# Reordered early engine queues in a fused perceiver block, with identity multiplications on TensorE before the first data

### What does this kernel compute?

```python
xn = layer_norm(ctx_1024, g1, b1)          # 4 x 1024 x 256
ln_lat = layer_norm(_layernorm(x), g2, b2) # 4 x 64 x 256
q = ln_lat @ Wq                            # inner width 1024
k, v = split(concatenate([xn, ln_lat], axis=1) @ Wkv)
weight = einsum('bhld,bhnd->bhln', q * scale, k * scale)
weight = where(full_mask, weight, neg)     # padded context tokens
out = einsum('bhln,bhnd->bhld', softmax(weight), v)
x = x + out @ Wout
x = x + cosine_attention_and_mlp(_layernorm(x))
x = x + mixture_of_experts(_layernorm(x))
```

### Which lines change?

The context loads follow the weights in SyncE's queue at once, each behind the read of its own start, and the value weight comes before the masks; the small vectors are loaded from ScalarE's queue. The small vectors of the later stages are turned in step 3 (`turn_small`), and `g1` and `b1` are turned with `g2` and `b2`. Half of the turned latents is evacuated by VectorE. Each batch's context is turned between the latents' key chunks; two key chunks of batch 0 are ahead of the first scores, two follow in step 0, and the first scores wait for the queries' evacuation and their own keys. The low half of the value weight is made on VectorE, and GpSimd clears its pads before the context's roots. In each step the attended values come before the projections, and the first output projection comes before the last step's turns. TensorE multiplies the identity by itself (`spin`) six times before the mask, seven times before the latents and four times before the queries, into a bank that nothing reads.

```diff
-    G_COL, G_LAT, G_SMALL = 0, 1, 4
-    G_Q = (2, 3, 5, 6)
-    PRO_BANK = (0, 1, 2, 3, 6, 4, 5)
+    G_COL, G_LAT = 0, 1
+    G_Q = (2, 3, 4, 5)
+    PRO_BANK = (0, 1, 2, 3, 6, 7)
+    LAT_BANK = (1, 4)
+    TURN_BANK = (2, 3, 6, 7)
+    SMALL_STEP = 3
     PRO = len(PRO_BANK)
...
-    PROJ = [("k", "lat", g) for g in range(QUADS)] + [("k", 0, g) for g in range(QUADS)]
+    PROJ = [("k", "lat", g) for g in range(QUADS)] + [("k", 0, 0), ("k", 0, 1)]
+    AHEAD = len(PROJ)
...
     FILL = (
-        (("v", "lat", (0, 0)), ("v", 0, (0, 0)), ("v", 0, (1, 0))),
+        (("k", 0, 2), ("k", 0, 3), ("v", "lat", (0, 0))),
+        (("v", 0, (0, 0)), ("v", 0, (1, 0))),
         (("v", "lat", (0, 1)), ("v", 0, (0, 1))),
-        (("v", 0, (1, 1)), ("k", 1, 0)),
+        (("k", 1, 0), ("v", 0, (1, 1))),
         (("k", 1, 1), ("k", 1, 2)),
-        (("k", 1, 3), ("v", 1, (0, 0))),
-        (("v", 1, (1, 0)), ("v", 1, (0, 1))),
-        (("v", 1, (1, 1)), ("k", 2, 0)),
+        (("v", 1, (0, 0)), ("v", 1, (1, 0))),
+        (("k", 1, 3), ("v", 1, (0, 1))),
+        (("k", 2, 0), ("v", 1, (1, 1))),
         (("k", 2, 1), ("k", 2, 2)),
-        (("k", 2, 3), ("v", "lat", (1, 0))),
-        (("v", 2, (0, 0)), ("v", 2, (1, 0))),
-        (("v", "lat", (1, 1)), ("v", 2, (0, 1))),
-        (("v", 2, (1, 1)), ("k", 3, 0)),
+        (("v", "lat", (1, 0)), ("v", 2, (0, 0)), ("v", 2, (1, 0))),
+        (("k", 2, 3), ("v", 2, (0, 1))),
+        (("k", 3, 0), ("v", "lat", (1, 1)), ("v", 2, (1, 1))),
         (("k", 3, 1), ("k", 3, 2)),
-        (("k", 3, 3), ("v", 3, (0, 0))),
-        (("v", 3, (1, 0)), ("v", 3, (0, 1))),
+        (("v", 3, (0, 0)), ("v", 3, (1, 0))),
+        (("k", 3, 3), ("v", 3, (0, 1))),
         (("v", 3, (1, 1)),),
...
-            for at, name in ((0, "L0_xattn_g2"), (DT, "L0_xattn_b2")):
-                sp.dma_start(gb2_rows[at:at + DT, :], t[name].rearrange("(t p) -> t p", p=P)).then_inc(ld_cols2, 16)
             for n in range(2):
                 half = slice(n * INNER // 2, (n + 1) * INNER // 2)
                 sp.dma_start(Wq[:, :, half], t["L0_xattn_Wq"][:, half].rearrange("(t p) n -> p t n", p=P)).then_inc(ld_wq[n], 16)
                 sp.dma_start(Wk[:, :, half], t["L0_xattn_Wkv"][:, half].rearrange("(t p) n -> p t n", p=P)).then_inc(ld_wk[n], 16)
-            sp.dma_start(vec_rows[V_EB1:V_MB1, :], t["L0_ffn_b1"].rearrange("e (t p) -> (e t) p", p=P)).then_inc(ld_vec, 16)
-            for at, name in ((V_MB1, "L0_attn_b1"), (V_LN1W, "L0_attn_ln1_w"), (V_LN1B, "L0_attn_ln1_b"),
-                             (V_LN2W, "L0_attn_ln2_w"), (V_LN2B, "L0_attn_ln2_b"), (V_G1, "L0_xattn_g1"),
-                             (V_B1, "L0_xattn_b1")):
-                n = t[name].shape[0] // P
-                sp.dma_start(vec_rows[at:at + n, :], t[name].rearrange("(t p) -> t p", p=P)).then_inc(ld_vec, 16)
-            for at, name in ((0, "L0_attn_W_Q"), (NH, "L0_attn_W_K")):
-                sp.dma_start(qkg_rows[at:at + NH, :], t[name].rearrange("i d a -> i (d a)")).then_inc(ld_qkg, 16)
-            sp.dma_start(qkg_rows[2 * NH:NQKG, :], t["L0_ffn_w_gate"]).then_inc(ld_qkg, 16)
-
-            def load_context(to, tiles, mask_to, starts):
-                for b in range(B):
-
-                    tokens = bass.ds(starts[b], tiles * P)
-                    sp.dma_start(to[:, b, 0:tiles, :],
-                                 t["ctx_1024"][b, tokens, :].rearrange("(p t) d -> p t d", t=tiles)).then_inc(ld_ctx[b], 16)
-                for b in range(B):
-                    tokens = bass.ds(starts[b], tiles * P)
-                    sp.dma_start(mask_to[:, b, 0:tiles * P],
-                                 t["mask_BxS2_bk0"][b:b + 1, tokens].broadcast_to([P, tiles * P])).then_inc(ld_mask, 16)
...
             sp.wait_ge(plan_ready, 1)
-            starts = [sp.value_load(plan[0:1, b:b + 1], min_val=0, max_val=N - WINDOW) for b in range(B)]
             with sp.If(sp.value_load(plan[0:1, B:B + 1], min_val=0, max_val=1) == 1):
-                load_context(keys, ST, mask_u8, starts)
+                starts = []
+                for b in range(B):
+                    starts.append(sp.value_load(plan[0:1, b:b + 1], min_val=0, max_val=N - WINDOW))
+                    load_tokens(keys, b, ST, starts[b])
                 load_values_weight()
+                for b in range(B):
+                    load_mask(mask_u8, b, ST, starts[b])
                 load_outputs_weight()
...
-                root(0)
-                root(1)
-                high_keys(0)
-                root(2)
-                high_keys(1)
-                root(3)
-
-                pool.wait_ge(pro_act, PRO)
                 for b in range(B):
                     zeros = slice(0, L) if b % 2 else slice(WINDOW, KEYS)
                     link(pool.memset(neg_mask[:, b, zeros], 0.0))
                     pads = slice(0, L) if e else slice(KEYS, WIDE)
                     link(pool.memset(p_sb[:, e, :, pads], 0.0))
                 pool.sem_inc(pad_ready, 1)
+                for b in range(B):
+                    root(b)
+                high_keys(0)
+                high_keys(1)
...
-                for n in range(2):
-                    half = slice(n * INNER // 2, (n + 1) * INNER // 2)
-                    pool.wait_ge(wv_high, n + 1)
-                    pool.tensor_tensor(Wv_low[:, :, half], Wv[:, :, half], Wv_high[:, :, half], ALU.subtract).then_inc(wv_low, 1)
...
+            def spin(times):
+
+                for _ in range(times):
+                    pe.matmul(bank[5][:, 0:P], ident[:], ident[:], start=True, stop=True)
+
             pe.wait_ge(ident_ready, 1)
+            spin(6)
             pe.wait_ge(kept_ready, 1)
             for k in range(2):
                 last = pe.transpose(bank[7][0:1, k * P:(k + 1) * P], kept[:, k:k + 1], ident[:])
             last.then_inc(window_ready, 1)
-            pe.wait_ge(ld_cols2, 32)
-            pe.transpose(bank[PRO_BANK[G_COL]][:, 0:2 * DT], gb2_rows[:], ident[0:2 * DT, 0:2 * DT]).then_inc(pro_done, 1)
+            pe.wait_ge(ld_cols2, 64)
+            pe.transpose(bank[PRO_BANK[G_COL]][:, 0:4 * DT], gb_rows[:], ident[0:4 * DT, 0:4 * DT]).then_inc(pro_done, 1)
+            spin(7)
             pe.wait_ge(z_lat_ready, 1)
             for d in range(DT):
                 for tt in range(TT):
-                    last = pe.transpose(bank[PRO_BANK[G_LAT]][:, d * TOK + tt * P:d * TOK + (tt + 1) * P],
+                    last = pe.transpose(bank[LAT_BANK[d]][:, tt * P:(tt + 1) * P],
                                         z_lat[:, tt, d * P:(d + 1) * P], ident[:])
             last.then_inc(pro_done, 1)
                                          start=(d == 0), stop=(d == DT - 1))
                 last.then_inc(pro_done, 1)
+            spin(4)
             pe.wait_ge(pro_act, G_LAT + 1)
-            queries(0)
-            queries(1)
-            pe.wait_ge(ld_vec, 16 * 8)
-            pe.wait_ge(ld_qkg, 16 * 3)
-            for d in range(DT):
-                pe.transpose(bank[PRO_BANK[G_SMALL]][:, d * NQKG:(d + 1) * NQKG], qkg_rows[:, d * P:(d + 1) * P], ident[0:NQKG, 0:NQKG])
-            pe.transpose(bank[PRO_BANK[G_SMALL]][:, P:P + NV], vec_rows[:], ident[0:NV, 0:NV]).then_inc(pro_done, 1)
-            queries(2)
-            queries(3)
+            pe.wait_ge(lat_half, 1)
+            for n in range(QUADS):
+                queries(n)
+
+            def turn_small():
+                pe.wait_ge(ld_vec, 16 * 6)
+                pe.wait_ge(ld_qkg, 16 * 3)
+                for d in range(DT):
+                    pe.transpose(bank[7][:, d * NQKG:(d + 1) * NQKG], qkg_rows[:, d * P:(d + 1) * P], ident[0:NQKG, 0:NQKG])
+                pe.transpose(bank[7][:, P:P + NV], vec_rows[:], ident[0:NV, 0:NV]).then_inc(small_turned, 1)
...
                 def turn_context(b):
                     pe.wait_ge(ctx_z, b + 1)
+                    pe.wait_ge(pro_act, G_Q[b] + 1)
                     for d in range(DT):
                         for j in range(ST):
-                            last = pe.transpose(bank[b][:, (d * ST + j) * P:(d * ST + j + 1) * P], keys[:, b, j, d * P:(d + 1) * P], ident[:])
...
                     if q == 0:
-                        pe.wait_ge(x_split, B + 1)
+                        pe.wait_ge(pro_act, PRO)
...
                         pe.wait_ge(pad_ready, 1)
+                        pe.wait_ge(xt_affine, 2)
...
-                    if i == 0:
-                        wait(pe, attn_ready, b - 1)
+                    if q == 0:
+                        pe.wait_ge(xt_affine, 3)
+                    elif q == QUADS:
+                        pe.wait_ge(small_read, 1)
+                    elif i == 0:
+                        pe.wait_ge(attn_ready, b - 1)
...
-                n = QUADS
-                for c in range(n):
-                    project(c)
-                turn_context(0)
-                for c in range(n, 2 * n):
-                    project(c)
-                    if c - n < B - 1:
```

(149 more changed lines are left out.)

14 lines of the change are left out of this document (7 added, 7 removed).

### Where does the old version spend its time?

One profiled execution on the slowest core, in us unless ns is written; L12 is line 12 of the kernel. 1 busy time (PEld: TensorE's weight loads), 2 busy tenths in 40 slices (PEclk: granted clock), 3 DMA queues, 4 the chain that ended last, 5 costly groups with the idle time before them and its releaser, 6 DMA issues.

```text
span 269.0 us, 5131 instructions
## 1 busy us (share of the span) xinstructions
PE 241.4 (90%) x1920; PEld 204.6 (76%) x1920; DVE 138.6 (52%) x368; ACT 109.2 (41%) x248; POOL 61.2 (23%) x90
## 2 busy tenths in 40 slices
PE   1799654999999999898889959999999999999994
PEld 0579642777768777775776559799998999999993
DVE  4451336663562476235523898421346767766651
ACT  2243651114423332332105000346853785766850
POOL 3230368263344334433312000141100000000000
PEclk9999985899999999999999997999999999999998
DMA  5677000000000000029405131345007587768401
GB/s 160 222 234 256 2 1 1 0 2 1 2 2 0 2 0 4 0 66 251 155 9 158 15 141 30 128 155 160 0 7 259 205 264 216 266 219 289 156 1 44
DMA packets 20861, 27.48 MB, mean 102 GB/s; under 512 B 5464, under 2 KB 16480, under 8 KB 20832
## 3 DMA queue, kind: packets, MB, share of 16 engines
q1 hardware_dynamic: 20832, 27.10, 31.5%
HBM read 26.84 MB, written 0.26 MB: 101 GB/s over the span
## 4 chain that ended last, share of the span: by engine, by line
PE 81%; DVE 9%; issue 3%; POOL 3%; ACT 2%; DMA 1%; DVEq 0%; SPq 0%; POOLq 0%
PE bank L712 11%; PE bank L703 10%; PE bank L1061 9%; PE bank L1111 8%; PE bank L757 5%; PE bank L740 4%; PE bank L727 4%; PE bank L654 4%; PE bank L1004 3%; PE bank L671 3%; PE bank L1031 3%; DVE kv L1700 3%; PE bank L1038 3%; PE bank L1011 3%; PE bank L1092 2%
## 5 line engine op out<-in xcount | busy, mean ns | idle before, releaser
L573 POOL TENSOR_SCALAR p_sb<-p_sb,rrec 128x320 f32<-128x320 f32 x32 | 34.3, 1083 | 51.5 <-DVE rrec L1532 51.5
L1229 ACT ACTIVATE p_sb<-s_sb,nmax_s 128x320 f32<-128x320 f32 x32 | 17.7, 555 | 44.8 <-DVE nmax_s L1518 44.8
L1061 PE MATMUL bank<-xg,eW 128*128 128x128 f32 x224 | 26.3, 275 | 0.0
L1061 PEld LDWEIGHTS bank<-xg,eW 128*128 128x128 f32 x224 | 25.6, 192 | 0.3 <-DVE spread L1796 0.3
L1518 DVE CUSTOM_DVE_ANT_0 s_sb<-bank,neg_mask 128x320 f32<-128x320 f32 x32 | 14.4, 488 | 20.2 <-PE bank L727 20.1
L1386 ACT ACTIVATE hT<-bank,vec_cols 128x128 f32<-128x128 f32 x56 | 18.4, 364 | 13.7 <-PE bank L1061 12.0
L703 PE MATMUL bank<-xT_high,Wk_high 128*128 128x256 f32 x80 | 17.6, 302 | 3.4 <-issue 2.7
L1543 DVE COPY v_ctx<-bank 128x512 f32<-128x512 f32 x16 | 11.1, 692 | 17.6 <-PE bank L712 17.6
L1816 DVE TENSOR_TENSOR eW_low<-eW,eW_high 128x2048 fp32r<-128x2048 f32 x7 | 16.0, 2292 | 6.6 <-ACT eW_high L1394 6.6
L1219 ACT ACTIVATE kT<-bank 128x512 f32<-128x512 f32 x16 | 9.6, 598 | 19.6 <-PE bank L703 19.6
L727 PE MATMUL bank<-kT,qT 64*64 64x320 f32 x128 | 12.9, 474 | 5.0 <-DVE xT_low L1494 4.3
(11 more groups left out here) (216 smaller groups left out, 491.9 us busy)
## 6 DMA issues: line engine op xcount, KB each, us to landing
eW<-in_L_ffn_W SPq DMA_DIRECT2D x16, 1024.0 KB, 5.3
aW<-in_L_attn_W SPq DMA_DIRECT2D x2, 1024.0 KB, 5.3
Wq<-in_L_xattn_Wq SPq DMA_DIRECT2D x2, 512.0 KB, 5.3
Wk<-in_L_xattn_Wkv SPq DMA_DIRECT2D x2, 512.0 KB, 6.4
keys<-in_ctx SPq DMA_DIRECT2D x4, 256.0 KB, 3.1
Wv<-in_L_xattn_Wkv SPq DMA_DIRECT2D x1, 1024.0 KB, 6.9
Wout<-in_L_xattn_Wout SPq DMA_DIRECT2D x1, 1024.0 KB, 8.8
aWV<-in_L_attn_W_V SPq DMA_DIRECT2D x2, 512.0 KB, 5.6
```

Of the source, the lines that this page charges most:

```text
L573: pool.tensor_scalar(here, here, rrec[:, j:j + 1], None, ALU.mult).then_inc(p_scaled, 1)
L1061: last = pe.matmul(bank[f % 4][:, 0:tokens], eW1[k][:, d, f * P:(f + 1) * P], tokens_in[:, d, :], start=(d == 0), stop=(d == DT - 1))
L1229: act.activation(p_sb[:, b % 2, j, data_cols(b)], s_sb[:, j, :], ACT.Exp, bias=nmax_s[:, j:j + 1], scale=-1.0, accum_out=rsum[:, n:n + 1]) ...
```

### What were the times without the change?

| what | value |
| --- | --- |
| time, median of 3 runs | 270.02 us (269.86 to 270.68) |
| the profiled execution's own time | 270.78 us |
| its span | 269.0 us |
| mean granted TensorE clock | 0.971 |
| TensorE matmul busy | 241.4 us, 90% of the span |
| VectorE, ScalarE, GpSimd busy | 138.6, 109.2, 61.2 us |
| chain that ended last, by engine | PE 81%, DVE 9%, issue 3%, POOL 3%, ACT 2%, DMA 1% |

### What was predicted before the run?

TensorE was taken as the bound from 44 us to 123 us, mostly waiting before. Gains of 8.0, 2.0, 2.5 and 2.5 us less 1 us of new waits gave net 14 us: 256.0 us expected, range 252.0 to 261.5 us.

### Did it help?

Run time went down by 6.4%.

The changed kernel takes 254.01 us (median; four executions, 251.13 to 255.50 us) against 270.35 us before: the ratio is 0.936, with a 95% interval of 0.928 to 0.944. The profiled execution took 254.22 us, with a span of 252.5 us against 269.0 us.

The account below looks back on a forecast made before the run.

Parts of the forecast that it names:

- Earlier first scores arrive at the end almost in full: TensorE, busy 78.88 of 79.60 us from 44 to 123 us, passes nearly all of an earlier first score multiplication to the end.
- Idle time removed: TensorE before the first scores: 2.6 us from 27, 3.5 us from 36 and 1.9 us from 42 us, 8.0 us gained.
- The half clock: TensorE from 42 to 48 us, at clock 0.50: half of its 4.10 busy us, 2.0 us gained.
- Warm queries: Queries at the start: identity multiplications hold the clock up before them, 2.5 us gained.
- Small savings: Latent evacuation halves side by side, fewer short waits ahead of key projections, earlier output projection: 2.5 us gained together, estimated.
- New waits: For the key evacuation ahead of the first scores and the split chain on VectorE: 1 us lost, estimated.
- the strongest counter-case: In sixteen steps, attention ahead of projections: TensorE waits 1 us more each, 16 us against 14 gained, 272 us; slower 0.03.

### Why was the prediction right, and which of its terms were mis-sized?

**The main cause.** The kernel became 16.3 us faster, where 14 us were forecast. Most of it comes from the order in which the engines take the context: TensorE used to run out of work before the first score multiplication, and no longer does. One kernel put back three things at once and kept the earlier loads and the identity multiplications: the context turned between the key chunks of batch 0 instead of those of the latents (TensorE and ScalarE), the later statistics behind the first splits with the value weight split on GpSimd (VectorE and GpSimd), and the first scores' wait for all four batches' splits. It took 265.18 us: 11.2 us of the gain were gone. Alone, the old turning order cost 6.0 us, and the old split order 2.4 us. Issuing the context loads 2.9 us later cost 0.3 us, leaving the multiplications out 0.9 us.

All of these prices but the last are uncertain by about 2 us. In the profiles of the kernels with one or both old orders and of the one with late loads the queries start at 8.9 us, in the changed kernel's at 11.27 us. Against a kernel with the new order whose queries start at 9.07 us, and which takes 251.96 us, the old turning order costs 8.0 us, the old split order 4.5 us, all three edits together 13.2 us, and late loads 2.3 us. By the first set of prices the two orders seem to cost more together than in sum, by the second they nearly add up; what the wait for all four batches costs by itself wasn't tried.

With both orders back 5.2 us of gain stayed. There the queries ended at 16.03 us against 19.77 us before, and the first scores started at 40.67 against 43.90 us, which is 3.2 us of it. Another 1.9 us arise from the first scores to the first turned row behind the attention, 96.48 us there against 98.40 us before. The order inside the steps and the earlier output projection act in that stretch; how they divide it wasn't tried.

**Earlier first scores arrive at the end almost in full: right in the profiled pair.** They moved from 43.90 to 28.84 us, 15.1 us. Two key chunks, 3.07 us, moved behind them, and as much came back in the steps, so that the first turned row behind the attention is 15.1 us earlier again (142.30 to 127.19 us).

**Idle time removed, forecast as 8.0 us: a little low.** Ahead of the first scores the kernel before lost 0.7, 2.7, 2.1 and 4.3 us in four waits between the queries and the scores, 9.8 us together; the changed kernel waits there for nothing. The forecast took three windows from 27 us on, which left out the 0.7 us at 20 us and 1.0 of the 2.1 us. Besides the 4.3 us for the splits these are the waits before (total us, times, longest):

```profile
PE bank L703 <- issue: 2.7, 1, 2.7
PE bank L680 <- DVE keys L1426: 2.1, 1, 2.1
...
PE bank L703 <- ACT qT L1176: 0.7, 1, 0.7
```

Two readings behind this term were off. TensorE doesn't mostly wait before the first scores: it is busy for 26.41 of 43.90 us. And 4.3 us isn't its longest single wait, which is the 4.5 us at the program's start for the mask's reduction.

Later in the attention four short waits of the kernel before, 0.7, 0.9, 0.2 and 0.5 us, are gone as well.

**The half clock, forecast as 2.0 us: a little low.** Before, the first scores took 1.34 us against 0.70 us in the chain, and the first three value chunks 5.98 us against 4.32 us, 2.3 us together; the last records of the key chunk ahead, 0.63 us a pair against 0.40 us, add to it. The granted clock was 0.50 (1.2 GHz) after the idle time there and is 1.00 now.

**Warm queries, forecast as 2.5 us: this term was mis-sized.** Seventeen multiplications of the identity, in three groups, were to bring the clock up before the queries. The forecast left out that they stand in front of the work. The queries did run at full speed, 7.07 us. But the second group of multiplications ran at half speed and held the latents, ready at 7.35 us, back to 8.88 us; the queries ended 0.17 us earlier than in the kernel without the multiplications (18.34 against 18.51 us), and the medians differ by 0.9 us, within the spread of either. With two multiplications moved ahead of a 0.5 us idle, the second group sped up midway, the queries started at 9.07 us, and the kernel took 251.96 us, 2.9 us less than without any. So the 2.5 us are to be had, but the change as made mostly didn't have them.

**Small savings, put at 2.5 us together without a row: not shown in this size.** These were the latents' evacuation in two halves side by side, fewer short waits ahead of the key chunks, and the earlier output projection; no run put one back alone. The rows show that the queries' wait for the evacuation is 0.76 us without the multiplications against 1.11 us before. The 0.7 us ahead of the first key chunk and the 0.5 us for the last step's probabilities, both counted above, are gone.

**New waits, forecast as 1 us: none where they were looked for.** They were looked for at the key evacuation ahead of the first scores and in VectorE's chain of splits. TensorE waits for nothing from 5.5 us to the end of the sixteen steps, so the strongest counter-case, 1 us more of waiting for the softmax in every step, didn't come up. One new wait came later: behind the attention VectorE stood still for 4.63 us and TensorE waited 1.79 us for the normalised rows (0.15 us before). In these rows of the timeline of the changed kernel "issue" says that the profile shows nothing that held it:

```profile
124.64 0.42 DVE L1698 TENSOR_TENSOR x<-bank,x_tok 128x256 f32<-128x256 f32 x1 [4.63 <-issue]
...
127.19 0.44 PE L921 MATMUL bank<-ident,z_sb 128*128 128x128 f32 x2 [1.79 <-DVE z_sb L1442]
```

In the six variants the same stop was 2.15 to 2.85 us, and TensorE waited at most 0.59 us there. What it is stays open.

**Not in the prediction:** 1.6 us of the difference between the two profiles arise in the self attention, which the change doesn't touch. There the time from the first turned row to the first hidden layer of the multilayer perceptron was 31.26 us before (142.30 to 173.56 us) and 29.64 us after (127.19 to 156.83 us). In both kernels TensorE waits 3.1 us for VectorE there; in the profiled execution before the clock then fell, in the one after it didn't. In the six variants' profiles the 32 records behind that wait took 3.84 to 6.78 us (5.47 us before, 3.84 us after), so the new order doesn't settle whether the clock falls there, and these 1.6 us are likely luck of the profiled pair. First the window of before, then that of after:

```profile
162.00:166.00 4.00, 4.00 (x24) 3.98 (x24) 3.17 (x6) 0.00 (x0) 0.00 (x0) 0.65 0.00 0
```

```profile
147.00:151.00 4.00, 4.00 (x29) 3.77 (x29) 3.96 (x7) 0.00 (x0) 0.00 (x0) 1.00 0.10 30
```

So the profiled pair's 16.5 us are 15.1 us of early work and 1.6 us of clock, less 0.2 us elsewhere. Of the 15.1 us the rows named here account for about 14: 9.8 and 2.3 us of waits, 2.3 us of half clock and 1.4 us of earlier queries (18.34 against 19.77 us), less 1.6 us for the new wait. The forecast of 14 us net came close in part by luck: the idle time and the half clock came out larger than forecast, the warm queries and the small savings smaller.

### What carries over to other kernels?

Before the first full step, follow what each piece of input needs from every engine in turn, and let the engine that bounds the later stage do work that depends on nothing while those chains run; here the order, with the first scores' wait, was worth 11 to 13 us and the earlier loads 0.3 to 2.3 us. Price a variant against a kernel whose start ran the same way, as a chance gain at the start can hide a cost behind it. When TensorE stands idle there, price what the half clock costs afterwards as well as the idle time. Multiplications that only keep TensorE busy stand in its queue ahead of real work: they should end when the data arrives, and leave no idle time among them.

### What did the runs show of the hardware?

**VectorE and GpSimd held each other up.** In the kernel before, a split of 128x512 on VectorE, two tensors read from SBUF, took 0.69 us alone; two of them beside GpSimd's subtraction for the value weight took 3.81 us, the longer one 2.82 us (40.93 to 43.75 us), which ended 0.55 us behind GpSimd's first half (40.43 to 43.20 us). The other way round, GpSimd's cast of 128x512 took 0.61 us alone in the kernel before, and 1.58 us in the changed kernel beside VectorE's subtraction for the value weight (28.02 to 29.24 us), 0.47 us behind whose end it ended. In both pairs the operation that started second ended about half a microsecond behind the first. GpSimd's subtraction itself, 128x1024, was not slowed: its second half took 2.80 us, most of it with VectorE idle, as long as the first. One of the same shape took 1.22 us on VectorE while GpSimd was idle. These rows of the kernel before stand right ahead of the first scores:

```profile
39.94 3.81 DVE L1494 TENSOR_TENSOR xT_low<-xt,xT_high 128x512 fp32r<-128x512 f32 x2 [2.91 <-POOL xT_high L539]
40.43 5.53 POOL L567 TENSOR_TENSOR Wv_low<-Wv,Wv_high 128x1024 fp32r<-128x1024 f32 x2
```

Both rows returned at these sizes (3.87 and 5.60 us) in the kernel with the old split order alone. By the table of the Trainium skill's "GPSIMD Engine Reference" (section 1, Specifications), GpSimd shares its SBUF interfaces with VectorE, with contention where a VectorE instruction has two SBUF inputs; the traces agree, 0.69 us alone and up to 2.82 us beside GpSimd.

**TensorE's first records ran at half speed while the granted clock read 1.00.** In the kernel before early query records start at 10.63, 11.06 and 11.48 us, 0.43 us apart, and from 16 us on about 0.22 us apart, in windows that all read 1.00. At the start of the program the spacing of the records tells the clock, and that column doesn't.

**With a 0.5 us idle among the first multiplications TensorE came up to speed later.** With the idle, at whose end a load landed at 5.5 us, the records were slow until the queries at 11.27 us; with it filled, they sped up between 6 and 8 us. The four kernels with late context loads, the old turning order, the old split order or both old orders had no idle there, and in each the queries started at 8.9 us; in three of them TensorE's instructions up to there are those of the changed kernel. The Trainium skill's "TensorE: Matmul & The Clock Gate" (Part 1) says that the number of slow multiplications at the start also differs from run to run of one kernel; the changed kernel's executions of 251.13 and 254.22 us, both with a mean granted clock of 1.00, fit that, but no second profile of it shows it.
